# Layer 0's q and k projection as float32 matmuls on unsplit operands, and the turned tile's low part all on GpSimd

## What was changed

The projection of q and k in layer 0 becomes one float32 matmul for each part of the channels, on `wqk_raw` and `x_raw`, in place of three on split operands. The splits of x and of its weights in layer 0 are gone from ScalarE and VectorE. The low part of the turned tile in layer 0, which VectorE computed for 2 of 8 chunks and GpSimd for 6, is computed by GpSimd alone, in one operation on all 8. ScalarE writes the high part in one copy instead of two, and the value matmuls wait for the whole low part before the first. The steps of the loads of x and tokens, of the shifts of the tokens and of GpSimd's low part of `v` are moved by one or so. Layer 1 is as before.

```diff
-def pool_from(layer, n):
-    return 2 if layer == 0 else 3 if n < NT - 2 else 6
+def pool_from(n):
+    return 3 if n < NT - 2 else 6
+def lo_parts(layer, n):
+    return (slice(0, NT),) if layer == 0 else (slice(0, pool_from(n)), slice(pool_from(n), NT))
...
-X_SPLIT = {(b, h): NT * (b - 2) + 3 + h for b in range(2, B) for h in range(2)}
-X_LO_TAKEN = {(b, h, k): h if b == 1 else NT * (b - 2) + 4 + KC * h + k
-              for b in range(1, B) for h in range(2) for k in range(KC)}
-X_LOAD = {(b, h): (1, 3)[h] if b == 2 else NT * (b - 2) + h for b in range(2, B) for h in range(2)}
-V_SHIFT = {(b, p): NT * (b - 1) + ((4, 5, 6, 7) if b == 1 else (3, 4, 5, 5))[p]
+X_LOAD = {(b, h): (2, 3)[h] if b == 2 else NT * (b - 2) + 1 + h for b in range(2, B) for h in range(2)}
+V_SHIFT = {(b, p): NT * (b - 1) + (4 if b == 1 else 3) + p
            for b in range(1, B) for p in range(NT // 2)}
...
-V_LO_TAKEN = {(b, p): step + 1 for (b, p), step in V_SPLIT.items() if b > 0}
-TOK_LOAD = {(b, h): (2, 4)[h] if b == 1 else NT * (b - 1) + 2 + h
+V_LO_TAKEN = {(b, p): step + 2 for (b, p), step in V_SPLIT.items() if b > 0}
+TOK_LOAD = {(b, h): (2, 4)[h] if b == 1 else NT * (b - 1) + 1 + 2 * h
             for b in range(1, B) for h in range(2)}
...
             def load_x(b, h):
-                sp.wait_ge(x_lo_done, KC * (2 * b + h - 1))
+                sp.wait_ge(qk_proj, 2 * (b - 1) + h + 1)
                 sp.dma_start(x_raw[:, :, half(h)], x_v[b, :, :, half(h)]).then_inc(x_loaded[h], 16)
...
             def project_qk(b, h):
...
+                pe.wait_ge(x_loaded[h], 16 * (b + 1))
                 for k in range(KC):
-                    pe.wait_ge(x_lo_done, KC * (2 * b + h) + k + 1)
-                    last = mm3(m_ps[:, h, :], wqk_hi[:, k, :], wqk_lo[:, k, :],
-                               in_hi[:, k, half(h)], in_lo[:, k, half(h)], k == 0, k == KC - 1)
+                    last = mm(m_ps[:, h, :], wqk_raw[:, k, :], x_raw[:, k, half(h)],
+                              k == 0, k == KC - 1)
                 last.then_inc(qk_proj, 1)
...
             def attend(layer, n):
...
-                pe.wait_ge(pt_lo_dve[layer], n + 1)
+                if layer == 0:
+                    pe.wait_ge(pt_lo_pool[0], n + 1)
+                else:
+                    pe.wait_ge(pt_lo_dve, n + 1)
...
             def take_hi(layer, n):
...
-                for part in (slice(0, pool_from(layer, n)), slice(pool_from(layer, n), NT)):
+                for part in lo_parts(layer, n):
                     copy(by_quadrants(pt_hi, n, part), by_chunks(n, part))\
                         .then_inc(pt_hi_done[layer], 1)
...
             for g in range(TILES + A_LAG + 1):
...
-                if H_LAG <= g < TILES + H_LAG:
-                    take_lo(0, g - H_LAG)
...
-                for b, h, k in at_step(X_LO_TAKEN, g):
-                    split_x_lo(b, h, k)
...
         @block.gpsimd
...
             def take_lo(layer, n):
-                pool.wait_ge(pt_hi_done[layer], 2 * n + 2)
-                part = slice(pool_from(layer, n), NT)
+                parts = lo_parts(layer, n)
+                pool.wait_ge(pt_hi_done[layer], len(parts) * (n + 1))
+                part = parts[-1]
```

More of the change, by code:

```diff
@@ L80 @@
 V_SPLIT |= {(b, p): NT * (b - 1) + 5 + p for b in range(1, B) for p in range(NT // 2)}
-V_LO_TAKEN = {(b, p): step + 1 for (b, p), step in V_SPLIT.items() if b > 0}
-TOK_LOAD = {(b, h): (2, 4)[h] if b == 1 else NT * (b - 1) + 2 + h
+V_LO_TAKEN = {(b, p): step + 2 for (b, p), step in V_SPLIT.items() if b > 0}
+TOK_LOAD = {(b, h): (2, 4)[h] if b == 1 else NT * (b - 1) + 1 + 2 * h
             for b in range(1, B) for h in range(2)}
 W0_FOLD = 3
-LOAD_W1 = NT * (B - 1) + 2
+LOAD_W1 = NT * (B - 1) + 3
 GRAM = {(b, i): NT * (b + 1) + 4 + i for b in range(OWN) for i in range(NT // 2)}
@@ L145, in attention_blocks @@
         wqk_raw = sb("wqk_raw", [P, KC, P])
-        wqk_hi = sb("wqk_hi", [P, KC, P], F32R)
-        wqk_lo = sb("wqk_lo", [P, KC, P], F32R)
         w0_whole = sb("w0_whole", [P, KC, C])
@@ L199, in attention_blocks @@
         tok0_loaded = sem("tok0_loaded")
-        wqk_hi_done, wqk_lo_done = sem("wqk_hi_done"), sem("wqk_lo_done")
-        x_hi_done, x_lo_done = sem("x_hi_done"), sem("x_lo_done")
         k_hi_done, k_lo_done, k0_twice, k_twice, q_hi_done, q_lo_done = (
@@ L207, in attention_blocks @@
                              "v_lo_done"))
-        scores, shifts, exps, blocks_turned, pt_hi_done, pt_lo_dve, pt_lo_pool, inv_sums, values = (
+        scores, shifts, exps, blocks_turned, pt_hi_done, pt_lo_pool, inv_sums, values = (
             sems(s) for s in ("scores", "shifts", "exps", "blocks_turned", "pt_hi_done",
-                              "pt_lo_dve", "pt_lo_pool", "inv_sums", "values"))
+                              "pt_lo_pool", "inv_sums", "values"))
+        pt_lo_dve = sem("pt_lo_dve")
         pt_moved = [[sem(f"pt_moved{block}_{slot}") for slot in range(2)] for block in range(2)]
@@ L280, in move_quadrants @@
                 if n >= 2:
-                    sp.wait_ge(pt_lo_dve[layer], n - 1)
+                    if layer == 1:
+                        sp.wait_ge(pt_lo_dve, n - 1)
                     sp.wait_ge(pt_lo_pool[layer], n - 1)
@@ L312, in _ @@
                 for b, h in at_step(TOK_LOAD, g):
-                    if h == 0:
-                        sp.wait_ge(v_lo_done, NT // 2 * b)
+                    sp.wait_ge(v_lo_done, NT // 2 * (b - 1) + NT // 4 * (h + 1))
                     load_tokens(b, h)
@@ L388, in attend @@
                 for m in range(NT):
-                    if m == pool_from(layer, n):
-                        pe.wait_ge(pt_lo_pool[layer], n + 1)
+                    if layer == 1 and m == pool_from(n):
+                        pe.wait_ge(pt_lo_pool[1], n + 1)
                     if t == 0 and m % 2 == 0:
@@ L508, in _ @@
                 mm(s_ps[0][:, 0, 0:P], token_mean[:, :], token_mean[:, :], True, True)
-            pe.wait_ge(wqk_lo_done, 1)
+            pe.wait_ge(wqk_loaded, 16)
             for h in range(2):
@@ L630, in copy @@
                 return nc.scalar.activation(o, i, ACT.Copy)
[L632 to L635, removed]
             def take_qk(b, h):
@@ L676, in exponentials @@
                     .then_inc(exps[0], 1)
[L678 to L683, removed]
             def double_k0(part, h):
@@ L695, in _ @@
                 split_v(0, h)
-                split_x(1, h)
             def take_fold(f):
@@ L723, in _ @@
                     take_qk(b, h)
-                for b, h in at_step(X_SPLIT, g):
-                    split_x(b, h)
                 for b, pair in at_step(V_SPLIT, g):
@@ L829, in turn_blocks, with take_lo @@
                     .then_inc(inv_sums[layer], 1)
-            def take_lo(layer, n):
-                dve.wait_ge(pt_hi_done[layer], 2 * n + 1)
-                part = slice(0, pool_from(layer, n))
+            def take_lo(n):
+                dve.wait_ge(pt_hi_done[1], 2 * n + 1)
+                part = lo_parts(1, n)[0]
                 nc.vector.tensor_tensor(by_quadrants(pt_lo, n, part), by_chunks(n, part),
                                         by_quadrants(pt_hi, n, part).bitcast(F32), ALU.subtract)\
-                    .then_inc(pt_lo_dve[layer], 1)
+                    .then_inc(pt_lo_dve, 1)
             def take_z_lo(n):
@@ L853, in take_qk_lo @@
                         qs[0:INTER, b % 2, half(h)]).then_inc(q_lo_done, 1)
[L855 to L858, removed]
             def add_gram(b):
@@ L888, in _ @@
             nc.vector.memset(z[:, :, Z_TWICE + C:Z_LO].bitcast(F32), 1.0).then_inc(ones_set, 1)
[L889 to L893, removed]
             for h in range(2):
@@ L1035, in _ @@
             turn_blocks(1, 1)
-            take_lo(1, 0)
+            take_lo(0)
             max_scores(2)
@@ L1043, in _ @@
                 if t - 2 < NT:
-                    take_lo(1, t - 2)
+                    take_lo(t - 2)
                 if t >= 5:
```

## What the kernel has to compute

```python
# layer 0: x is (8, 256, 32, 32), N = 1024, q and k have 64 channels
v = einsum('oc,bcn->bno', Wv, xf); q = einsum('ic,bcn->bni', Wq, xf); k = einsum('ic,bcn->bin', Wk, xf)
relation = softmax(einsum('bni,bim->bnm', q, k) / dist, axis=-1)
y = einsum('bnm,bmo->bno', relation, v)      # then u = Wu y
x = relu(batch_norm(u) + x)                  # moments over the batch
# layer 1: group norm, qkv with 256 channels, softmax attention, projection, + x
```

## Where the time went without the edit

| | before |
|---|---|
| time, median of 3 runs | 465.5 us (461.27 to 469.31) |
| profiled execution, span of the slowest core | 461.0 us |
| spans of the 8 cores | 452.0 to 461.0 us |
| TensorE busy | 406.4 us (88%) |
| VectorE busy | 395.1 us (86%) |
| ScalarE busy | 293.5 us (64%) |
| GpSimd busy | 218.4 us (47%) |
| chain that ended last, by engine | VectorE 53%, TensorE 31%, issue 7%, DMA 5% |

### One profiled run, no edit

One profiled execution on the slowest core, in us unless ns is written; L12 is line 12 of the kernel. 1 busy time (PEld: TensorE's weight loads), 2 busy tenths in 40 slices (PEclk: granted clock), 3 DMA queues, 4 the chain that ended last, 5 costly groups with the idle time before them and its releaser, 6 DMA issues.

```text
span 461.0 us, 7592 instructions; the slowest of 8 cores (452.0 to 461.0 us)
## 1 busy us (share of the span) xinstructions
PE 406.4 (88%) x2670; PEld 363.9 (79%) x2670; DVE 395.1 (86%) x624; ACT 293.5 (64%) x537; POOL 218.4 (47%) x145
## 2 busy tenths in 40 slices
PE   5777789899898988998899899899998998999994
PEld 4446679788787977887888889788888997888994
DVE  1499999999999999999999999999969437568872
ACT  2658668667867776787678777677847524344641
POOL 0264664676367638645764665486624401002321
PEclk8578899999999999999999999999999999799999
DMA  6828748845874686568458844774664300024443
GB/s 162 265 50 231 177 92 195 218 115 119 202 205 94 160 205 159 116 155 213 137 109 222 211 100 97 163 186 105 134 188 100 83 1 0 2 46 92 105 98 118
DMA packets 52533, 62.57 MB, mean 136 GB/s; under 512 B 5584, under 2 KB 45648, under 8 KB 52048
## 3 DMA queue, kind: packets, MB, share of 16 engines
q1 hardware_dynamic: 51952, 61.04, 53.7%
q10 hardware_dynamic: 544, 1.05, 0.9%
HBM read 19.60 MB, written 1.05 MB: 45 GB/s over the span
## 4 chain that ended last, share of the span: by engine, by line
DVE 53%; PE 31%; issue 7%; DMA 5%; ACT 2%; SPq 2%; POOL 0%; ACTq 0%; DVEq 0%
DVE turned L824 19%; PE a_ps L338 14%; DVE pexp L812 12%; PE m_ps L338 9%; PE s_ps L338 7%; DVE pt_lo L834 6%; DVE in_lo L799 5%; DVE z L842 3%; DMA x_raw<-x_dram 2%; DMA pt<-turned 2%; DVE kt L799 2%; DVE qs L799 2%; SPq L285 1%; DVE inv_sum L828 1%; DVE neg_max L1014 1%
## 5 line engine op out<-in xcount | busy, mean ns | idle before, releaser
L338 PE MATMUL a_ps<-v,pt_hi 128*128 128x256 f32 x1088 | 206.3, 290 | 34.8 <-DVE pt_lo L834 34.2
L338 PEld LDWEIGHTS a_ps<-v,pt_hi 128*128 128x128 f32 x1088 | 171.2, 193 | 52.6 <-DVE pt_lo L834 51.8
L1069 POOL TENSOR_TENSOR pt_lo<-pt,pt_hi 128x768 fp32r<-128x768 f32 (+2 forms) x72 | 132.7, 1843 | 169.1 <-ACT pt_hi L630 169.1
L338 PE MATMUL a_ps<-v,pt_lo 128*128 128x256 f32 x544 | 155.1, 285 | 0.0
L824 DVE STREAM_TRANSPOSE turned<-pexp 128x1024 f32<-128x1024 f32 x72 | 148.4, 2061 | 6.8 <-ACT pexp L754 3.7
L674 ACT ACTIVATE pexp<-pexp,neg_max 128x1024 f32<-128x1024 f32 x64 | 73.8, 1153 | 69.0 <-DVE neg_max L817 68.7
L338 PEld LDWEIGHTS a_ps<-v,pt_lo 128*128 128x128 f32 x544 | 105.3, 194 | 0.0
L630 ACT ACTIVATE pt_hi<-pt 128x256 fp32r<-128x256 f32 (+3 forms) x144 | 82.3, 619 | 27.1 <-DMA pt<-turned 26.6
L812 DVE CUSTOM_DVE_ANT_0 pexp<-s_ps,fixed 128x1024 f32<-128x1024 f32 x64 | 77.8, 1215 | 6.5 <-PE s_ps L338 6.5
L338 PE MATMUL s_ps<-kt,qs 128*128 128x512 f32 x256 | 71.8, 404 | 2.1 <-ACT kt L630 2.1
L1055 POOL TENSOR_TENSOR tok<-tok,shift 128x512 f32<-128x512 f32 x32 | 42.7, 1347 | 45.2 <-DMA tok<-x_tok_dram 25.9
(11 more groups left out here) (127 smaller groups left out, 416.1 us busy)
## 6 DMA issues: line engine op xcount, KB each, us to landing
pt<-turned SPq DMA_DIRECT2D x288, 128.0 KB, 2.7
tok<-x_tok_dram SPq DMA_DIRECT2D x15, 512.0 KB, 6.1
x_raw<-x_dram SPq DMA_DIRECT2D x14, 512.0 KB, 4.5
kt<-kt SPq DMA_DIRECT2D x7, 512.0 KB, 4.9
x_raw<-x_dram ACTq DMA_DIRECT2D x2, 512.0 KB, 9.8
tok<-qkv_w_dram SPq DMA_DIRECT2D x1, 768.0 KB, 7.2
out_dram<-u SPq DMA_DIRECT2D x3, 256.0 KB, 3.1
fixed<-consts_dram SPq DMA_DIRECT2D x1, 576.0 KB, 14.4
```

What stands on the lines that cost most here:

```text
L338: return nc.tensor.matmul(o, a, b, start=start, stop=stop)
L1069: nc.gpsimd.tensor_tensor(by_quadrants(pt_lo, n, part), by_chunks(n, part), by_quadrants(pt_hi, n, part).bitcast(F32), ALU.subtract)\
```

## On the chip

The kernel now needs 5.6% less time.

| | before | after |
|---|---|---|
| time, median of 5 runs each | 467.5 us (461.27 to 473.26) | 438.65 us (438.59 to 453.93) |
| ratio of after to before, 95% interval | | 0.944 (0.939 to 0.950) |
| profiled execution, span of the slowest core | 461.0 us | 436.9 us |
| scores stage, median of 8 cores | 325.7 us | 301.5 us |
| scores stage, a tile | 5.17 us | 4.79 us |

On the 465.5 us known at the prediction the ratio is worth 26 us (23 to 29). The scores stage runs from the start of layer 0's first score matmuls to that of the last records of score matmuls of its 64 tiles, so it holds 63 steps. Some executions had cores at a lower granted clock (0.80 to 0.94 of full speed instead of 0.95 to 0.99) and took longer; ratios, times given for one or two executions, and stage times are from executions and cores that did not.

The account below looks back on a forecast made before the run. VectorE bounds layer 0 before, TensorE after: its 23.5 us idle less 4 us float32 cost gives at most about 20 us in 250, 24 over layer 0; a quarter off leaves 18, so 447 us from 465.5, range 436 to 459.

Parts of the forecast that it names:

- That VectorE is the limit, 48.9 us busy of 50: Layer 0: VectorE, busy 48.9 to 49.2 us of each 50, sets the pace, with TensorE close behind at 45.8 to 46.1.
- That float32 costs TensorE 0.65 us a batch more: Layer 0's projection: 0.85 us per 512 columns replaces three 0.23 us passes, some 0.65 us more a batch, 4 us in 250.
- That GpSimd's operation grows to about 2.5 us: Low part of layer 0's turned tile: GpSimd's part grows from 768 to 1024 columns, from 1.89 to about 2.5 us.
- That at most 24 us can be won over layer 0, because TensorE's idle time ahead of the value matmuls was 23.5 us in 250: Layer 0: TensorE's idle 23.5 us less float32 cost leaves at most about 20 us in 250, 24 us in all.
- That a quarter of the gain is lost on the longer path to the low part: Layer 0: value matmuls now wait for GpSimd's whole, longer low part, so a quarter comes off the gain, leaving 18 us.
- The path as the prediction drew it: Layer 0, last value matmul to tile after next: z, doubling, high copy, low part, matmuls; 7.6 us inside 9.4 for two tiles.
- The other side, 472 us at 5.3 us a tile: Layer 0: the longer chain behind ScalarE's in-order work and GpSimd's shifts sets 5.3 us a tile, 472 us; no separate chance.

## Looking back

### Why the prediction was right on the direction and 8 us short

The main cause of the outcome: in layer 0 VectorE's time set the pace, and the change took 51.7 us in 250 off it. With about the same load given back to VectorE on spare data, and everything else as changed, the kernel took 463.8 us, 0.999 of the time before (0.994 to 1.004). The opposite run, the kernel before with nothing but this time taken off VectorE, was not made. Below, "the stage" is the time from layer 0's first score matmuls to its last: 325.7 us before, 301.5 after. "In 250" means from 75 to 325 us of the kernel before, "in 230" from 75 to 305 us of a kernel with the change.

**That VectorE is the limit, 48.9 us busy of 50.** Right, by that run. Of the two halves, the move of the low part alone gave 441.6 us and 76% of the gain in the stage. The float32 projection alone gave 450.8 us in one execution and 41%.

**That float32 costs TensorE 0.65 us a batch more.** Right. Half of a batch's projection stands in the chain of the trace with 1.72 us for its four records, against 1.39 us from the first of six to the next work before: 0.66 us a batch. A record takes 592 ns where the split passes took 392 to 394.

**That GpSimd's operation grows to about 2.5 us.** Right: 2.40 us.

**That at most 24 us can be won over layer 0, because TensorE's idle time ahead of the value matmuls was 23.5 us in 250.** This is the step that failed. The kernel in which GpSimd computes only half of the turned tile's low part, with TensorE's work and the float32 cost as in the kernel after, ran the stage in 294.0 us. That is 31.7 us under before, where the prediction had a ceiling of 24. A small part of the gap is the scaling: 23.5 less 4 us in 250 makes 25.4 us over the 325.7 of the stage, not 24. The rest is the reading. The idle time of the matmul rows understates what TensorE could give back, because the records of pipelined matmuls run on past the start of a wait. The weight loads of the same matmuls had 36.1 us idle in 250 before. Of that, the kernel with half of the low part left out still has 7.9 in 230. So about 11% of the stage, 36 us, was to be had before some 4.6 us of float32 cost (seven batches), not the 9.4% of the matmul rows.

The Trainium skill, page Perfetto Trace Analysis, section Identifying the Most-Contended Engine, says that the busy share of matmuls is not a good measure of how close TensorE is to its peak, and that its headroom is judged by the useful arithmetic done or by the busy share of weight loads. The trace agrees: from 75 to 325 us of the kernel before, matmuls were busy 226.5 us of 250 (91%) and weight loads 205.7 (82%).

**That a quarter of the gain is lost on the longer path to the low part.** Right in kind. The change reached 24.2 of those 31.7 us, so 7.5 us, 24%, were still lost, and they came back in the stage when GpSimd's work on the low part was halved (301.5 to 294.0 us). That the share came out near a quarter is luck: no row stood behind the quarter. Taking about 15 us of matmuls off TensorE brought the stage only 2.0 us, as TensorE then waited 15.4 us in 230 for the low part instead of 7.8 on the same core. A quarter off the ceiling of 31.7 us would have been 24 us in place of 18, and some 442 us in place of 447. The measured 438.65 us is lower still, partly because the ratio of the whole times gives 26 us where the stage gives 24.2.

**The path as the prediction drew it**, from a tile's last value matmul over ScalarE to the low part of the tile after next, 7.6 us in 9.4. Right in part. In the chain of the kernel after, from 75 to 305 us, it ends two of TensorE's waits, at 115 and 236 us. Ahead of three others, at 161, 216 and 291 us, stands a late landing of the DMA that moves the turned tile (5.73, 6.35 and 4.25 us, where the median is 2.7), a step that the prediction did not have. Between 207 and 216 us the chain goes round the loop of the turned tile's two buffers: low part done, four DMA issues, landing, high copy, low part, 9.5 us for two tiles.

**The other side, 472 us at 5.3 us a tile**, did not come. The value matmuls waited for GpSimd 9.5 us in 230, with a longest wait of 1.9 us.

### What to carry to other kernels

Read an engine's room from the rows that end sharply: TensorE's from the weight loads, not from matmul records with tails. To show that an engine's time is the limit, give the time back on data that nobody reads; this separates it from all that a change moved beside it. When the limit moves, price the next loops as well, and with the late landings and not only the median one: here the way to the low part keeps TensorE from its own pace (4.79 us a tile, 4.67 with half of GpSimd's low part left out). Three of the five waits named above have a late landing of the turned tile ahead of them, and a third buffer for it or fewer issues would be the next thing to look at (not tried).

### What the runs showed of the hardware

VectorE and GpSimd waited for each other in this kernel when VectorE subtracted two tensors that lie in SBUF, the on-chip memory of the core. The timeline of the kernel before, from 141.8 us (start, us, engine):

```profile
141.81 0.83 DVE L834 TENSOR_TENSOR pt_lo<-pt,pt_hi 128x256 fp32r<-128x256 f32 x1
142.31 1.48 POOL L1062 TENSOR_TENSOR v<-tok,v 128x512 fp32r<-128x512 f32 x1
142.56 1.78 DVE L799 TENSOR_TENSOR in_lo<-x_raw,in_hi 128x512 fp32r<-128x512 f32 x1
143.75 2.29 POOL L1069 TENSOR_TENSOR pt_lo<-pt,pt_hi 128x768 fp32r<-128x768 f32 x1
```

VectorE's 512 columns started inside GpSimd's operation, which ended at 143.79 us, and were done at 144.34, 0.55 us later: 1.78 us where the fastest took 0.67. GpSimd's next took 2.29 us where most took 1.85. The fastest low part of 256 columns took 0.39 us and the mean 0.68; for x's it was 0.67 and 0.98. Where GpSimd was idle at their start, the 21 such low parts took 0.41 us on average and the 14 of x 0.68; where it was at work, the other 26 took 0.90 and the other 6 took 1.68. So about 20 of the 51.7 us that the change took off VectorE in 250 us were such waiting, by an estimate from these rows (47 times 0.29 and 20 times 0.31 us over the fastest). With the longer operations on GpSimd but the x split on VectorE, the x split's mean was 1.23 us. VectorE's operations with one input in PSUM kept their length beside GpSimd (0.47 to 0.50 us for the low part of `z`), and so did the transpose, with its one input in SBUF (2.00 to 2.10 us). The Trainium skill, page SBUF — State Buffer, section Who interferes with whom, says that a VectorE instruction with two SBUF inputs contends with a GpSimd instruction that reads SBUF, and calls the port pair that the two share "an exclusive lock". The trace agrees: 1.78 us against 0.67, done 0.55 us after GpSimd's operation ended.
